# A state-space block's step tables: which engine does which side job at which of 32 scan steps

## The chip, the core and the metric

The kernel runs on one core of a Trainium2 chip. The time is the device time of one execution in microseconds. Five engines work side by side, each through its own instructions in program order, and wait for each other through semaphores: PE (matmuls and transposes), DVE (vector), ACT (activation functions, copies with scale and bias), POOL (vector, no access to PSUM) and SP, which only issues DMAs.

## The reference

The input x has 2 x 2048 tokens of 256. Three blocks follow each other, each behind a layer norm: a mixture of experts (8 experts, top 2, capacity 640), a Mamba block with an MLP, and the same mixture of experts again. The change touches the middle block alone:

```python
xz = einsum('btd,ed->bte', xn, in_proj_w);  x_in, z = split(xz, 2)        # 512 each
x_conv = silu(sum(conv_w[:, k] * x_pad[:, k:k + t, :] for k in range(4)) + conv_b)
x_dbl = einsum('bte,fe->btf', x_conv, x_proj_w)                          # 64 + 16 + 16
dt = softplus(einsum('btr,er->bte', dt_low, dt_proj_w) + dt_proj_b)
# for each t:  h = h * exp(dt_t * A) + (dt_t * u_t) * B_t;   y = sum over s of h * C_t
y = (ys + x_conv * D) * silu(z);   x = x + y @ out_proj_w.T
x = x + square(relu(rmsnorm(x) @ c_fc_w.T)) @ c_proj_w.T
```

## The kernel before

The middle block (function mamba) works on 8 chunks of 512 tokens. Channels are on the partitions: 512 channels are 4 tiles of 128. The recurrence over time is DVE's scan instruction, one for each of the 4 tiles and 16 states, 64 to a chunk. A *turn* is the recurrence of one chunk k: 32 steps n, of which the first 16 belong to channel tiles 0 and 1, the last 16 to tiles 2 and 3; a step does one state for two tiles.

What a step costs each engine:
- SP (line 1012) loads the rows of B and of C of this state, spread over all partitions, 256 KB each, into one of 4 buffers. It runs up to 4 steps ahead.
- ACT (line 1284, recorded as L1155) writes the decay exp(dt A) into PSUM, two steps ahead, once the products and the masked copy of the step before the last are done.
- POOL (line 1367) writes dB = (dt u) B for both tiles into one of 2 buffers. It waits for the scans of step n-2 (line 1366) and for B.
- DVE does the two scans (line 1460), the products with C (line 1467) and a masked copy of the last column (line 1476). At n % 4 == 1 POOL does the second product (line 1356), two steps later.
- PE (line 1146) adds the products into the output banks, by transposes that accumulate; a step counts as read only then.

Twice per turn DVE multiplies the sum by SiLU(z), the *gate* (line 1444): behind the scans of step 16, for tiles 0 and 1, and behind the scans of step 0 of the next turn, for tiles 2 and 3. It waits for ACT's SiLU and for PE's transposes of all 16 steps.

Beside this, one turn carries the *front* of chunk k+1 (norm, transposes T, in_proj x and z, convolution c, x_dbl xp, dt) and the *back* of chunk k-1 (out projection out, RMS norm, fc, square q, pj), and what is left of chunk k itself. Which engine does what at which step stands in three tables, LATE (chunk k), EARLY (chunk k+1) and BACK (chunk k-1). Each entry gives a step for PE, ACT, DVE and POOL; function items places it behind that step's own work on ACT and POOL, ahead of it on PE. Names of the tables: dt = matmul and the two copies for softplus; sp = its Exp and Ln on ACT, tiles of half a chunk; add = POOL's last part of softplus (L1333); du = dt u on POOL (L1337); sz = SiLU of z; hr, xa = scaled rows and the residual sum; v = rsqrt on POOL. All side jobs share two PSUM banks in the order of their PE steps (RING, BANK), so a job waits until its bank was read.

Three more waits matter. add waits for sp's Ln (line 1332). SP's store of x_dbl's B and C rows (send, line 1014) stands behind the loads of step SEND_AT and waits until ACT has copied xp. The order is fixed in the program: an engine that waits for one entry holds up all that stands behind it. Turn 0 has no back, turn 7 no front; turns 1 to 6 are a loop of three rounds of two. Behind turn 7 the back of chunk 7 runs alone (the *tail*).

Of the kernel before, what the change touches and what calls it, by code (L numbers as in the profile page):

```python
# [768 lines left out]
def mamba(nc, X, C, PS, sums, mamba_w, mamba_c, bc_dram):  # L769
# [8 lines left out]
    with ctx:  # L778
# [25 lines left out]
        hT = sb("hT", [P, DK, CT])  # L804
# [56 lines left out]
        def state(n, j):  # L861
# [5 lines left out]
        _ = None  # L867


        LATE = {  # L870
            ("dt", 2): (0, 1, _, _), ("dt", 3): (3, 4, _, _), ("sp", 1): (_, 6, _, _), ("add", 1): (_, _, _, 10),
            ("du", 1): (_, _, _, 13), ("sz", 0): (_, 15, _, _), ("g", 0): (18, 19, _, _), ("g", 1): (18, 19, _, _),
            ("xn", 0): (_, 30, _, _),
        }
        EARLY = {
            ("xr", 0): (_, 2, _, _), ("T", 0): (4, 5, _, _), ("T", 1): (5, 6, _, _), ("x", 0): (7, 8, _, _), ("x", 1): (8, 9, _, _),
            ("c", 0): (9, 10, _, _), ("c", 1): (10, 11, _, _), ("x", 2): (11, 12, _, _), ("x", 3): (12, 13, _, _), ("c", 2): (13, 14, _, _),
            ("c", 3): (14, 15, _, _), ("silu", 0): (_, 15, _, _), ("z", 0): (17, 18, _, _), ("xp", 0): (19, 20, _, _),
            ("dt", 0): (21, 22, _, _), ("dt", 1): (22, 23, _, _), ("sp", 0): (_, 24, _, _), ("z", 1): (26, 27, _, _),
            ("add", 0): (_, _, _, 28), ("du", 0): (_, _, _, 30), ("z", 2): (29, 30, _, _), ("z", 3): (30, 31, _, _),  # L880
        }
        BACK = {
            ("g", 2): (1, 2, _, _), ("g", 3): (2, 3, _, _),
            ("out", 0): (4, 5, _, _), ("out", 1): (6, 7, _, _), ("sq", 0): (_, 8, _, _), ("v", 0): (_, _, _, 14),
            ("hr", 0): (_, 14, _, _), ("xa", 0): (_, _, _, 16), ("hT", 0): (15, 16, _, _), ("hT", 1): (16, 17, _, _), ("xa", 1): (_, _, _, 18),
            ("fc", 0): (20, 21, _, _), ("fc", 1): (23, 24, _, _), ("fc", 2): (24, 25, _, _), ("q", 0): (_, 25, _, _),
            ("fc", 3): (25, 26, _, _), ("q", 1): (_, 26, _, _), ("pj", 0): (27, 28, _, _), ("pj", 1): (28, 29, _, _),
        }

        RING = sorted((use for table in (LATE, EARLY, BACK) for use in table if table[use][ON_PE] is not None),  # L890
# [56 lines left out]
        def read(use, k):  # L947
            return f_r if in_first(use, k) else b_r[BANK[use]]

        SEND_AT = 26  # L950

        def run(eng, turn, front, back, last_yz):

# [30 lines left out]
        def _(sp):  # L984
# [14 lines left out]
            def load(k, p, s):  # L999

                n = p * DS + s
                for j, landed in ((0, b_in), (1, c_in)):
                    if n >= NBC or not is_first(k):
                        if j == 0:
                            sp.wait_ge(dB_ok, k * STEPS + (n - NBC + 1))
                        else:
                            if on_pool((n - NBC) % STEPS, 1):
                                wait_product(sp, k, n - NBC, 1)
                                sp.sem_inc(c_free, 1)
                            wait_product(sp, k, n - NBC, 0 if on_pool((n - NBC) % STEPS, 1) else 1)  # L1010
                    src = bc_dram[bass.ds(k, 1), j, s:s + 1, :].rearrange("o q t -> (o q) t")
                    sp.dma_start(BC[:, s % NBC, j, :], src.to_broadcast([P, CT])).then_inc(landed[s % NBC], 16)

            def send(k):
                wait_read(sp, k, ("xp", 0))
                sp.dma_start(bc_dram[bass.ds(k, 1), :, :, :].rearrange("o j s t -> (o j s) t"),
                             XD[DR:XPR, :]).then_inc(bc_out, 16)
# [5 lines left out]
            def turn(k, par, has_front, has_back):  # L1023
                sp.wait_ge(bc_out, k * 16 + 16)
                for p in range(PAIRS):
                    for s in range(DS):
                        load(k, p, s)
                        if p * DS + s == SEND_AT and has_front:
                            send(k + 1)
# [456 lines left out]
def build(nc, x, gate, gate_b, b1, b2, w1, w2, mamba_w, mamba_c, out):  # L1486
    ctx = ExitStack()
    with ctx:
        keep = buf_maker(nc, ctx, "keep")
        X = keep("X", [P, TT, D])  # L1490
        C = {
            "whole": ctx, "sems": {},
            "ident": keep("ident", [P, P]), "upper": keep("upper", [P, P], BF16), "onesb": keep("onesb", [P, P], BF16),
            "gate": keep("gate", [P, DK, EXPERTS]), "gb": keep("gb", [P, EXPERTS]), "rank": keep("rank", [P, EXPERTS]),
            "region": keep("region", [P, EXPERTS]), "b1": keep("b1", [P, EXPERTS * FK]),
        }
        PS = ctx.enter_context(nc.psum_tensor("PS", [P, 8, 512], FP32))
        xrows = nc.dram_tensor("xrows", (TOKENS, D + TOPK), FP32, kind="Internal").ap()
        sums = nc.dram_tensor("sums", (TOKENS, D), FP32, kind="Internal").ap()
        setup(nc, C, gate, gate_b, b1)  # L1500
        tokens_to_experts(nc, "0", X, C, PS, xrows, sums, w1, w2, b2, x)
        bc_dram = nc.dram_tensor("bc_rows", (MCH, 2, DS, CT), FP32, kind="Internal").ap()
        mamba(nc, X, C, PS, sums, mamba_w, mamba_c, bc_dram)
        clear(nc, C, ("r", "e"))
        tokens_to_experts(nc, "1", X, C, PS, xrows, out, w1, w2, b2, None)
# [105 lines left out]
```

## Time and profile before

| | |
|---|---|
| three runs | 2106.13, 2115.82, 2117.54 us; median 2115.82 |
| the profiled execution | 2106.13 us, its span 2104.3 us |
| granted TensorE clock, mean | 0.889 of full speed |
| first experts block, to 560 us | DVE busy 371.4 of 560 us |
| middle block, 560 to 1565 us | DVE 911.5, PE 840.9, POOL 787.1, ACT 653.3 of 1005 us |
| second experts block, from 1565 us | DVE 357.3 of 539 us |

The busy times are those of the answer by stretches. The page shows the same in 40 slices, each digit a tenth of the slice (here of 52.6 us):

```profile
DVE  5857676675479999999999999999924776666765
POOL 1246555457377888878788788888610456454555
PEclk8589999998789799999999999997985599999998
```

The turns lie in the slices in which DVE shows 9. In the timelines a row merges neighbouring instructions of one kind; its second number is the time from the first start to the last end, and a bracket gives the idle time before it and what ended that. Engine starts of neighbouring instructions overlap by some tens of nanoseconds. Step n of a turn is said to start where the first of its scans starts.

### The profile page before, as it was taken

What the parts mean: (1) busy time and instruction counts of PE and PEld (TensorE: products, weight loads), DVE (VectorE), ACT (ScalarE), POOL (GpSimd) and SP (SyncE); (2) the same over time, 40 slices, a digit from 0 to 9 for tenths busy, and PEclk for the clock granted to TensorE, in tenths of its full rate; (3) what the DMA queues carried; (4) which work ended last, traced back from release to release, by engine and by line L of the source; (5) the groups of instructions that cost most, each with busy time, mean ns of one, the idle gap of its engine ahead of it and who ended that gap; (6) DMA issues with size and microseconds to landing.
All of it is one profiled execution on the core that took longest, in us unless ns stands there. A gap on an engine that the chain in (4) does not pass through costs nothing. (4 is left out here: it accounts for less than half of the span.)

```text
span 2104.3 us, 36222 instructions
## 1 busy us (share of the span) xinstructions
PE 1711.2 (81%) x10792; PEld 1417.0 (67%) x10793; DVE 1640.2 (78%) x2887; ACT 985.2 (47%) x1603; POOL 1315.4 (63%) x823
## 2 busy tenths in 40 slices
PE   5379898996578798988898798986757298999996
PEld 5279898996245555655565655655537298999996
DVE  5857676675479999999999999999924776666765
ACT  2333332332266577766767676766521433332331
POOL 1246555457377888878788788888610456454555
PEclk8589999998789799999999999997985599999998
DMA  5244343342345444445444545444306234343341
GB/s 191 90 110 103 73 91 80 76 88 39 140 137 162 144 137 154 140 144 151 140 153 141 143 132 158 143 145 155 105 1 200 81 75 97 72 87 70 83 71 24
DMA packets 161024, 238.02 MB, mean 113 GB/s; under 512 B 29370, under 2 KB 85296, under 8 KB 160304
## 3 DMA queue, kind: packets, MB, share of 16 engines
q1 hardware_dynamic: 130096, 198.84, 30.5%
q0 software_dynamic: 30720, 36.53, 10.4%
q8 instruction: 117, 1.92, 0.4%
q14 instruction: 91, 0.75, 0.1%
HBM read 202.57 MB, written 38.34 MB: 114 GB/s over the span
## 5 line engine op out<-in xcount | busy, mean ns | idle before, releaser
L1367 POOL TENSOR_TENSOR m_dB<-m_DTU,m_BC 128x1024 f32<-128x1024 f32 x256 | 602.8, 2360 | 155.4 <-DVE PS L1460 81.8
L1460 DVE TENSOR_TENSOR_SCAN PS<-PS,m_ST,m_dB 128x512 f32<-128x512 f32 x448 | 553.1, 1272 | 33.8 <-POOL m_dB L1367 26.1
L1155 ACT ACTIVATE PS<-m_DT,m_A 128x512 f32<-128x512 f32 x512 | 332.1, 681 | 212.9 <-DVE m_ST L1476 212.0
L1146 PEld LDWEIGHTS PS<-keep_ident,m_G 128*128 128x128 f32 x2048 | 256.4, 151 | 161.0 <-issue 72.4
L1146 PE MATMUL PS<-keep_ident,m_G 128*128 128x128 f32 x2048 | 296.3, 292 | 61.6 <-POOL m_G L1356 40.7
L1467 DVE TENSOR_TENSOR m_G<-PS,m_BC 128x512 f32<-128x512 f32 x448 | 298.0, 672 | 0.0
L605 PE MATMUL PS<-e_xh,e_wh 128*128 128x256 f32 x1008 | 294.1, 292 | 2.9 <-issue 2.6
L662 ACT ACTIVATE e_hh<-e_u 128x512 fp32r<-128x512 f32 x252 | 157.9, 633 | 283.7 <-DVE e_u L718 275.8
L605 PE MATMUL PS<-e_xl,e_wh 128*128 128x256 f32 x1008 | 288.6, 286 | 0.0
L605 PE MATMUL PS<-e_xh,e_wl 128*128 128x256 f32 x1008 | 288.1, 286 | 0.0
L623 PE MATMUL PS<-e_wh,e_hh 128*128 128x256 f32 x1008 | 281.5, 279 | 0.0
L623 PE MATMUL PS<-e_wl,e_hh 128*128 128x256 f32 x1008 | 280.6, 278 | 0.0
L623 PE MATMUL PS<-e_wh,e_hl 128*128 128x256 f32 x1008 | 280.1, 278 | 0.0
L536 POOL DMA_INDIRECT out<-e_ysb,e_six x80 | 133.1, 1664 | 164.2 <-DVE e_ysb L742 146.6
L530 POOL DMA_INDIRECT e_xin<-xrows,e_gix x160 | 198.2, 1239 | 57.6 <-issue 45.3
L536 POOL DMA_INDIRECT sums<-e_ysb,e_six x80 | 135.9, 1699 | 150.8 <-DVE e_ysb L742 133.6
L737 DVE TENSOR_TENSOR e_ysb<-PS,e_b 128x512 f32<-128x512 f32 x80 | 55.2, 690 | 188.1 <-PE PS L623 184.0
L605 PEld LDWEIGHTS PS<-e_xl,e_wh 128*128 128x128 f32 x1008 | 198.3, 197 | 2.7 <-issue 2.7
L605 PEld LDWEIGHTS PS<-e_xh,e_wh 128*128 128x128 f32 x1008 | 197.9, 196 | 0.8 <-DVEq L493 0.4
L605 PEld LDWEIGHTS PS<-e_xh,e_wl 128*128 128x128 f32 x1008 | 197.2, 196 | 0.0
L718 DVE TENSOR_TENSOR e_u<-PS,keep_b 128x512 f32<-128x512 f32 x252 | 170.0, 687 | 30.5 <-PE PS L605 20.1
L623 PEld LDWEIGHTS PS<-e_wl,e_hh 128*128 128x128 f32 x1008 | 189.3, 188 | 0.0
(205 smaller groups left out, 3098.7 us busy)
## 6 DMA issues: line engine op xcount, KB each, us to landing
m_BC<-bc_rows SPq DMA_DIRECT2D x512, 256.0 KB, 3.8
layer_raw<-w SPq DMA_DIRECT2D x64, 512.0 KB
xrows<-r_xn SPq DMA_DIRECT2D x16, 512.0 KB, 4.2
keep_X<-x SPq DMA_DIRECT2D x4, 1024.0 KB, 9.6
sums<-keep_X SPq DMA_DIRECT2D x4, 1024.0 KB, 11.0
out<-keep_X SPq DMA_DIRECT2D x4, 1024.0 KB, 11.2
keep_X<-sums SPq DMA_DIRECT2D x3, 1024.0 KB, 14.0
e_xin<-xrows,e_gix POOLq DMA_INDIRECT x160
```

What stands on the lines that cost most here:

```text
L530: G.indirect_dma_start(out=xin[:, c % CPE, t, :], out_offset=None, in_=xrows, in_offset=column(gix, c, t), bounds_check=last_token, oob_is ...
L536: G.indirect_dma_start(out=sums, out_offset=column(six, c, t), in_=ysb[:, c % CPE, t, :], in_offset=None, compute_op=ALU.add, bounds_check ...
L605: last = M(PS[:, B_S1 + pair, m * CH:(m + 1) * CH], a, r, start=(n == 0), stop=(n == len(terms) - 1))
L623: last = M(PS[:, B_Y + c % 2, t * D:(t + 1) * D], a, r, start=(n == 0), stop=(n == len(terms) - 1))
L662: A(hh[:, c % 2, 2 * pair:2 * pair + 2, :], u[:, pair, :, :], ACT.Relu).then_inc(hh_ok, 1)
L718: V.tensor_tensor(u[:, pair, :, :], PS[:, B_S1 + pair, :].rearrange("p (m c) -> p m c", m=2), b1.unsqueeze(2).to_broadcast([P, 2, CH]), AL ...
L737: V.tensor_tensor(ysb[:, c % CPE, :, :], PS[:, B_Y + c % 2, :].rearrange("p (t d) -> p t d", t=CHT), b2.unsqueeze(1).to_broadcast([P, CHT, ...
L1146: last = M(PS[:, B_Y + j, ts], G[:, n % NG, j, ts], C["ident"][:, :], is_transpose=True, start=False, stop=(s == DS - 1 and a == CTT - 1))
L1155: return nc.scalar.activation(out, in_, func, **kw)
L1367: G_.tensor_tensor(dB[:, s % 2, :, :], DTU[:, es, :], BC[:, s % NBC, 0:1, :].to_broadcast([P, 2, CT]), ALU.mult).then_inc(dB_ok, 1)
L1460: V.tensor_tensor_scan(HS[:, :] if on_pool(n, j) else state(n, j), state(n, j), dB[:, s % 2, j, :], ST[:, s, e:e + 1], ALU.mult, ALU.add). ...
L1467: V.tensor_tensor(G[:, n % NG, j, :], state(n, j), BC[:, s % NBC, 1, :], ALU.mult).then_inc(g_ok, 1)
```

## The change

Entries of the three tables get other step numbers, and the store of B and C goes from behind the loads of step 26 to behind those of step 22. No operation is added or removed. The whole diff:

```diff
@@ -868,23 +868,23 @@
         LATE = {
-            ("dt", 2): (0, 1, _, _), ("dt", 3): (3, 4, _, _), ("sp", 1): (_, 6, _, _), ("add", 1): (_, _, _, 10),
-            ("du", 1): (_, _, _, 13), ("sz", 0): (_, 15, _, _), ("g", 0): (18, 19, _, _), ("g", 1): (18, 19, _, _),
+            ("dt", 2): (0, 1, _, _), ("dt", 3): (3, 4, _, _), ("sp", 1): (_, 6, _, _), ("add", 1): (_, _, _, 8),
+            ("du", 1): (_, _, _, 9), ("sz", 0): (_, 15, _, _), ("g", 0): (18, 19, _, _), ("g", 1): (18, 19, _, _),
             ("xn", 0): (_, 30, _, _),
         }
         EARLY = {
...
-            ("dt", 0): (21, 22, _, _), ("dt", 1): (22, 23, _, _), ("sp", 0): (_, 24, _, _), ("z", 1): (26, 27, _, _),
-            ("add", 0): (_, _, _, 28), ("du", 0): (_, _, _, 30), ("z", 2): (29, 30, _, _), ("z", 3): (30, 31, _, _),
+            ("z", 1): (20, 21, _, _), ("dt", 0): (21, 22, _, _), ("dt", 1): (22, 23, _, _), ("z", 2): (23, 24, _, _),
+            ("sp", 0): (_, 24, _, _), ("add", 0): (_, _, _, 26), ("du", 0): (_, _, _, 27), ("z", 3): (28, 29, _, _),
         }
         BACK = {
             ("g", 2): (1, 2, _, _), ("g", 3): (2, 3, _, _),
-            ("out", 0): (4, 5, _, _), ("out", 1): (6, 7, _, _), ("sq", 0): (_, 8, _, _), ("v", 0): (_, _, _, 14),
-            ("hr", 0): (_, 14, _, _), ("xa", 0): (_, _, _, 16), ("hT", 0): (15, 16, _, _), ("hT", 1): (16, 17, _, _), ("xa", 1): (_, _, _, 18),
-            ("fc", 0): (20, 21, _, _), ("fc", 1): (23, 24, _, _), ("fc", 2): (24, 25, _, _), ("q", 0): (_, 25, _, _),
-            ("fc", 3): (25, 26, _, _), ("q", 1): (_, 26, _, _), ("pj", 0): (27, 28, _, _), ("pj", 1): (28, 29, _, _),
+            ("out", 0): (4, 5, _, _), ("out", 1): (6, 7, _, _), ("sq", 0): (_, 9, _, _), ("v", 0): (_, _, _, 11),
+            ("hr", 0): (_, 13, _, _), ("xa", 0): (_, _, _, 14), ("hT", 0): (15, 16, _, _), ("hT", 1): (16, 17, _, _), ("xa", 1): (_, _, _, 16),
+            ("fc", 0): (24, 25, _, _), ("fc", 1): (25, 26, _, _), ("q", 0): (_, 26, _, _), ("fc", 2): (26, 27, _, _),
+            ("fc", 3): (27, 28, _, _), ("q", 1): (_, 28, _, _), ("pj", 0): (29, 30, _, _), ("pj", 1): (30, 31, _, _),
         }
@@ -947,7 +947,7 @@
-        SEND_AT = 26
+        SEND_AT = 22
```

DVE's own order is the same in both. The banks of the side jobs still alternate; z 1 has bank 0 as before, z 2 bank 1, z 3 bank 0.

Below, what stands in a row on POOL in turn 0, steps 8 to 13, where m_dB is dB, m_G the product, m_DT<-m_DT,m_sp is add and m_DTU is du. Before, from dB of step 8:

```order
L1367 TENSOR_TENSOR m_dB<-m_DTU,m_BC 128x1024 x3
L1333 TENSOR_TENSOR m_DT<-m_DT,m_sp 128x1024
L1367 TENSOR_TENSOR m_dB<-m_DTU,m_BC 128x1024
L1356 TENSOR_TENSOR m_G<-m_HS,m_BC 128x512
L1367 TENSOR_TENSOR m_dB<-m_DTU,m_BC 128x1024 x2
L1337 TENSOR_TENSOR m_DTU<-m_DT,m_U 128x1024
```

Now, from the same dB:

```order
L1367 TENSOR_TENSOR m_dB<-m_DTU,m_BC 128x1024
L1333 TENSOR_TENSOR m_DT<-m_DT,m_sp 128x1024
L1367 TENSOR_TENSOR m_dB<-m_DTU,m_BC 128x1024
L1337 TENSOR_TENSOR m_DTU<-m_DT,m_U 128x1024
L1367 TENSOR_TENSOR m_dB<-m_DTU,m_BC 128x1024 x2
L1356 TENSOR_TENSOR m_G<-m_HS,m_BC 128x512
```

add went ahead of dB(9) and dB(10), du ahead of dB(10) to dB(13). The same engine at the end of turn 0, before, from dB(28):

```order
L1367 TENSOR_TENSOR m_dB<-m_DTU,m_BC 128x1024
L1333 TENSOR_TENSOR m_DT<-m_DT,m_sp 128x1024
L1367 TENSOR_TENSOR m_dB<-m_DTU,m_BC 128x1024 x2
L1337 TENSOR_TENSOR m_DTU<-m_DT,m_U 128x1024
L1367 TENSOR_TENSOR m_dB<-m_DTU,m_BC 128x1024
L1356 TENSOR_TENSOR m_G<-m_HS,m_BC 128x512
```

Now, from dB(24):

```order
L1367 TENSOR_TENSOR m_dB<-m_DTU,m_BC 128x1024 x3
L1333 TENSOR_TENSOR m_DT<-m_DT,m_sp 128x1024
L1367 TENSOR_TENSOR m_dB<-m_DTU,m_BC 128x1024
L1356 TENSOR_TENSOR m_G<-m_HS,m_BC 128x512
L1337 TENSOR_TENSOR m_DTU<-m_DT,m_U 128x1024
L1367 TENSOR_TENSOR m_dB<-m_DTU,m_BC 128x1024 x4
L1356 TENSOR_TENSOR m_G<-m_HS,m_BC 128x512
```

add now stands between dB(26) and dB(27), and du behind the product that POOL has anyway between dB(27) and dB(28). On SP, the loads of B and C (line 1012) and the store of x_dbl (line 1016) in turn 0:

```order
-L1012 DMA m_BC<-bc_rows 128x512 x54
+L1012 DMA m_BC<-bc_rows 128x512 x46
 L1016 DMA bc_rows<-m_XD 32x512
-L1012 DMA m_BC<-bc_rows 128x512 x10
+L1012 DMA m_BC<-bc_rows 128x512 x18
```

The store went from behind 27 steps' loads to behind 23 steps' loads.

## Rows read from the trace of the kernel before

**Rows 1.** Timeline of DVE in turn 2: start, duration (us), engine, line, operation, idle before.

```profile
853.83 1.27 DVE L1460 TENSOR_TENSOR_SCAN PS<-PS,m_ST,m_dB 128x512 f32<-128x512 f32 x1
...
856.84 2.45 DVE L1460 TENSOR_TENSOR_SCAN PS<-PS,m_ST,m_dB 128x512 f32<-128x512 f32 x2
```

**Rows 2.** Waits of DVE from 580 to 1530 us: in total, times, longest.

```profile
DVE m_YT L1444 <- ACT m_SZ L1155: 15.5, 8, 3.3
...
DVE PS L1460 <- issue: 7.8, 2, 3.9
...
DVE m_YT L1444 <- PE PS L1146: 0.7, 1, 0.7
```

**Rows 3.** Timeline of POOL in turn 2: dB(8), dB(10), add, product of step 9.

```profile
846.02 2.37 POOL L1367 TENSOR_TENSOR m_dB<-m_DTU,m_BC 128x1024 f32<-128x1024 f32 x1
...
852.74 2.37 POOL L1367 TENSOR_TENSOR m_dB<-m_DTU,m_BC 128x1024 f32<-128x1024 f32 x1 [1.26 <-DVE PS L1460]
...
855.06 2.37 POOL L1333 TENSOR_TENSOR m_DT<-m_DT,m_sp 128x1024 f32<-128x1024 f32 x1
...
859.71 1.27 POOL L1356 TENSOR_TENSOR m_G<-m_HS,m_BC 128x512 f32<-128x512 f32 x1
```

**Rows 4.** Timeline of ACT: Exp and Ln of step 6 in turns 0, 2, 3, 7.

```profile
616.51 2.13 ACT L1155 ACTIVATE m_sp<-m_sp 128x1024 f32<-128x1024 f32 x2
...
848.36 2.13 ACT L1155 ACTIVATE m_sp<-m_sp 128x1024 f32<-128x1024 f32 x2
...
968.82 2.13 ACT L1155 ACTIVATE m_sp<-m_sp 128x1024 f32<-128x1024 f32 x2
...
1435.88 2.13 ACT L1155 ACTIVATE m_sp<-m_sp 128x1024 f32<-128x1024 f32 x2
```

**Rows 5.** Timeline of DVE: step 9 starts in turns 0, 3 and 7.

```profile
622.92 1.28 DVE L1460 TENSOR_TENSOR_SCAN PS<-PS,m_ST,m_dB 128x512 f32<-128x512 f32 x1
...
972.63 1.27 DVE L1460 TENSOR_TENSOR_SCAN PS<-PS,m_ST,m_dB 128x512 f32<-128x512 f32 x1
...
1439.60 1.28 DVE L1460 TENSOR_TENSOR_SCAN PS<-PS,m_ST,m_dB 128x512 f32<-128x512 f32 x1
```

**Rows 6.** Timeline of DVE: the gate at step 16 of turns 2, 3 and 7.

```profile
883.27 1.22 DVE L1444 TENSOR_TENSOR m_YT<-PS,m_SZ 128x1024 f32<-128x1024 f32 x1 [1.64 <-ACT m_SZ L1155]
...
1003.72 1.23 DVE L1444 TENSOR_TENSOR m_YT<-PS,m_SZ 128x1024 f32<-128x1024 f32 x1 [3.29 <-ACT m_SZ L1155]
...
1467.85 1.23 DVE L1444 TENSOR_TENSOR m_YT<-PS,m_SZ 128x1024 f32<-128x1024 f32 x1 [0.44 <-ACT m_SZ L1155]
```

**Rows 7.** Timelines of turn 2: Exp and Ln of step 24; step 27 starts.

```profile
912.91 2.13 ACT L1155 ACTIVATE m_sp<-m_sp 128x1024 f32<-128x1024 f32 x2
...
918.77 2.45 DVE L1460 TENSOR_TENSOR_SCAN PS<-PS,m_ST,m_dB 128x512 f32<-128x512 f32 x2
```

**Rows 8.** Turn 2: copy of x_dbl, store, step 23 starts; loads' time to landing, 880 to 915.

```profile
899.85 0.59 ACT L1155 ACTIVATE m_XD<-PS 96x512 f32<-96x512 f32 x1 [0.74 <-PE PS L1088]
...
907.33 0.35 SPq L1016 DMA_DIRECT2D bc_rows<-m_XD  x1
...
904.90 2.46 DVE L1460 TENSOR_TENSOR_SCAN PS<-PS,m_ST,m_dB 128x512 f32<-128x512 f32 x2
...
DMA to landing us min/median/max: 3.1/3.7/4.9
```

**Rows 9.** Turn 2: matmuls of one pj; turn 7: second square, step 29, transposes, last gate.

```profile
928.60 3.62 PE L1115 MATMUL PS<-m_MW,m_TH 128*128 128x256 f32 x16
...
1504.84 1.06 ACT L1155 ACTIVATE m_TH<-m_TH 128x1024 f32<-128x1024 f32 x1
...
1510.58 1.28 DVE L1460 TENSOR_TENSOR_SCAN PS<-PS,m_ST,m_dB 128x512 f32<-128x512 f32 x1
...
1517.72 3.91 PE L1146 MATMUL PS<-keep_ident,m_G 128*128 128x128 f32 x32
...
1521.72 1.23 DVE L1444 TENSOR_TENSOR m_YT<-PS,m_SZ 128x1024 f32<-128x1024 f32 x1 [0.81 <-issue]
```

## The prediction

> **What bounds the kernel now.** I read the page first: its slices show DVE at nine tenths or more through the middle stage and lower outside it, so only there can a change of the step tables act. Then the list of waits of DVE in that stage, then the timelines of the four engines side by side, for one turn at a time.
>
> In the stage DVE does the same thing 256 times: two scans, two products with C (one on some steps, where POOL has the other), a masked copy. A step lasts 3.01 us where POOL has the second product [rows 1] and 3.62 us elsewhere: steps 23 to 26 of turn 2 take 918.77 - 904.90 = 13.87 [rows 7, 8], one of them the short kind. In all that time DVE idles for the gate's SiLU, 15.5 us over eight turns, 7.8 us at the two returns of the loop and 0.7 us for PE [rows 2]; the rest is under a microsecond. So DVE is the bound, an operation moved on another engine can gain only out of those 15.5 us, and whatever makes DVE wait inside a turn is a loss in full. The reader is to look for one thing: does the move make DVE wait for POOL (dB), for SP (the rows of B), or for PE (the gate)?
>
> How far POOL may be late: dB of step n may start when the scans of step n-2 are done, 2.5 us after step n-2 starts, and must be there when step n starts, 6.6 to 7.2 us after step n-2 starts. It takes 2.36 us, 2.32 from start to start [rows 3]. So about 2.3 us of slack at a time, and POOL issues in program order: what stands between two dB, waits included, comes out of that slack.
>
> **Term A: add and du of the second half, from steps 10 and 13 to 8 and 9.** In turn 2 step 9 starts at 853.83 and step 10 at 856.84 [rows 1]. ACT ends the Exp and Ln that `add` needs at 848.36 + 2.13 = 850.49 [rows 4]. Before, `add` stood behind dB(10) and found it done (855.06, no idle [rows 3]). Now it stands behind dB(8), which is done at 848.4 [rows 3], and POOL waits: add 850.55, dB(9) 852.87 to 855.2. Step 9 wanted it at 853.83: DVE waits 1.5. Then du follows at 855.2, dB(10) 857.5 to 859.9; step 10 would start at 855.3 + 3.0 = 858.3: another 1.6. Sum 3.1. In turn 3 the Ln ends at 970.95 and step 9 starts at 972.63: add 971.0, dB(9) done 975.7, 3.1, then 1.6, sum 4.7. In turn 7: 1438.01 against 1439.60, sum 4.9. In turn 0 (no back half): 618.64 against 622.92, sum 2.2 [rows 4, 5].
>
> Part of this is given back. At step 16 DVE waits for the SiLU of z anyway: 1.64 us in even, 3.29 us in odd turns [rows 6]. That time is set by PE, which works without a pause from `out` to the c of step 14 and delays ACT behind it; PE's order there stays. A DVE that comes 3.1 or 4.7 us later waits only the 0.44 that is left where nothing but ACT's own chain counts (turn 7 [rows 6]): the gate moves by 3.1 - 1.64 + 0.44 = 1.9, and by 4.7 - 3.29 + 0.44 = 1.9. POOL's product for step 9 now comes 2.4 us later and pushes PE by about 1 us; it is still ahead of DVE then. So A = 2.2 (turn 0) + 6 x 1.9 + 4.9 (turn 7, no reserve) = 18.5. Bounds: 0, if the Ln came a dB earlier, to 2.2 + 3 x 3.1 + 3 x 4.7 + 4.9 = 30.5, nothing given back. I take 18.5.
>
> **Term B: add and du of the next chunk's first half, from 28 and 30 to 26 and 27.** The Exp and Ln stay at step 24, and z 2 is now copied ahead of them (0.48 us). Before: start 912.91, end 915.04 [rows 7]; now 915.5. dB(26) starts 2.5 us after step 24 (918.77 - 3.62 - 3.01 - 3.62 = 908.52) and is done at 913.4; `add` waits until 915.6, dB(27) 917.9 to 920.3; step 27 wanted it at 918.77 [rows 7]: 1.6. At step 27 POOL also has its product for step 25 (1.27 [rows 3]), and then du: dB(28) starts at 920.2 + 1.25 + 2.3 = 923.75, done 926.1; step 28 would start at 920.35 + 3.61 = 923.96: another 2.2. Sum 3.8 in each of seven turns with a next chunk, with no reserve behind: B = 26.6. Low bound: no wait for the Ln, only the heap add, product, du against the slack: 1.2 x 7 = 8. High: both operations and half the Ln naked, 4.7 + 1 each, 40.
>
> **Term C: the store of B and C from step 26 to 22.** SP must wait until ACT has copied x_dbl, 899.85 + 0.59 = 900.44 [rows 8]. At step 26 that was long past. At 22 SP stands there from about 892 and with it everything behind: B for step 23. It now goes out after the store, whose own issue takes 0.35 us [rows 8], at about 901.1, and such a load needs 3.1 to 4.9 us, in the middle 3.7 [rows 8]: it lands at 904.8, dB(23) ends at 907.2, step 23 wanted it at 904.90 [rows 8]: 2.4. Seven times: C = 16.8; by the shortest and the longest landing 12.6 and 25.
>
> The Trainium skill, in "DMA: Bandwidth & Descriptors", section "Anatomy of one DMA — SWDGE (gpsimd) path", fits a transfer as 2.0 us and its bytes at 436 GB/s. An estimate by it for 256 KB is 2.6 us, C would be about 9, and the load would be nearly hidden; the trace's shortest is 3.1 us on this SP queue, and it decides.
>
> **Term D: fc and pj later, z 2 and z 3 earlier.** At a turn's end PE now has both `pj` at steps 29 and 30. pj 0 needs the second square: it ends at 1505.9, 2.55 us after step 27 started (1510.58, step 29, less two steps), and will end as long after step 29 starts. From there PE in a row: pj 0 4.3 (3.62 for 16 matmuls, and the two ahead of them), a step's transposes 0.9, pj 1 4.3, two steps' transposes 1.8 [rows 9]: done 13.9 us after step 29 started (2.55 + 4.3 + 0.9 + 4.3 + 1.8). The gate behind the next turn's first scans is reached after 3.0 + 3.6 + 3.6 + 2.4 = 12.6: a wait of 1.4 at four turn ends (at the two returns of the loop the 3.9 us cover it [rows 2]): 5.6. z 3 no longer ends late in turn 0, where the gate waited 0.7 for PE: -0.7. The last gate started at 1521.72 [rows 9]; now 1510.58 + 13.9 = 1524.5: 2.8, on the path, since the tail hangs on it. D = 7.7; bounds 0 (PE's reserve holds) and 17 (half of the 3.62 us more at each of five ends, if PE's clock is at its lower level for part of them). hr one step earlier frees ACT 1.7 us ahead of the SiLU, but A has used that wait up. In the tail q 0 now stands ahead of fc 2; ACT still waits for PE's last fc: nothing.
>
> **Sum.** 18.5 + 26.6 + 16.8 + 7.7 = 69.6 us. The profiled execution took 2106.13, 2104.3 of it span, so 2175.7. The median of the three is 9.7 above it; I take half of that: 2180.
>
> **Rivals.**
> 1. POOL's two terms stand, SP and PE hide theirs (loads land early enough, PE catches up): 2106 + 45 + 5 = 2156. For it: PE and SP both idle often. Against: each has less slack here than its term costs.
> 2. Only the heap counts: ACT's Ln is ready in time and terms A, C, D vanish: 2106 + 8 + 5 = 2119. Against it: `add` would have to find the Ln done, and the rows have it end after dB(8) and dB(26).
> 3. Faster: hr at step 13 instead of 14 takes 1.7 us from ACT ahead of the SiLU. If dB is never late, the gate's wait shrinks by 1.2 in three turns (to 0.44) and 1.7 in three, 8.7, and 0.7 in turn 0: 2106 - 9 + 5 = 2102. It decides if the Ln ends 2.1 us earlier against DVE than in these rows. In turn 0 it does nearly, in no other turn. PE's chain is also only 0.2 us behind the SiLU.
> 4. Worse: PE idles at each new wait, and its clock falls from 2.4 to 1.2 GHz. For it: the granted clock is under 1 in most slices of the page already. Against: PE's chains are mostly full. With D at its high bound and the long landings: 2106 + 18.5 + 26.6 + 25 + 17 + 5 = 2198.
>
> Chances: forecast 0.62, rival 1 0.18, rival 2 0.07, rival 3 0.04, rival 4 0.09. The range 2142 to 2202 leaves out rivals 2 and 3 and a little of each end. About 0.5% is what a measurement of this kernel can tell from no change; faster 0.03, within 0.03 (rival 3 in part, and an A and B that shrink to nothing), slower 0.94.
>
> **What would show it.** DVE gets a new releaser in its list of waits: POOL's dB, of 1.5 to 3.1 us at steps 9 and 10 (16 waits) and 27 and 28 (14 waits), together near 65 us, and at step 23 (7 waits) 2.4 us each, near 17. POOL waits for ACT's m_sp 15 times in the turns, where it did not once. The waits for m_SZ fall from 15.5 to 8 x 0.44 = 3.5. The gate waits for PE 1.4 us at four turn starts. The stage outside the turns keeps its length. If DVE's waits for dB stay under 10 us in all, the forecast is wrong in its main step; if they appear only at steps 9, 10, 27, 28, term C was wrong.

## The result, and the profile after

The changed kernel takes 2188.65 us (median of four, 2187.09 to 2190.24), the kernel before on the same chip 2110.98 (median of four, 2104.26 to 2117.54): 1.0368 times as long, 95% interval 1.0327 to 1.041. The forecast was 2180, its range 2142 to 2202. The profiled execution took 2187.2 us against 2106.13, so 81.1 us are to be placed.

The page of after, its row of slices for VectorE (DVE) and the one for TensorE's (PE's) granted clock: DVE drops from nines to a mix of sevens, eights and nines in the middle stage, and the granted clock loses some of its nines there:

```profile
DVE  4857676765498989978889888989944757666675
PEclk8589999997887999989899899989687589999998
```

The list of waits of DVE from 590 to 1617 us (in total, times, longest) answers to [rows 2]. The first wait for POOL's dB, 26.9 us, is the start of the stage and was there before (26.1); the other 36 are new, 87.0 us. One more wait of this kind, 1.5 us at step 10 of turn 7, the list puts down to ACT:

```profile
DVE PS L1460 <- POOL m_dB L1367: 113.9, 37, 26.9
DVE m_YT L1444 <- issue: 8.3, 2, 6.7
DVE PS L1460 <- issue: 7.0, 2, 3.6
DVE m_YT L1444 <- PE PS L1146: 5.1, 3, 1.7
DVE m_YT L1444 <- ACT m_SZ L1155: 3.8, 8, 0.5
DVE PS L1460 <- ACT PS L1155: 2.5, 3, 1.5
```

POOL's own list shows what held dB up: the loads of B (12 times; seven of them, 45.4 us, are dB of step 23, behind the store, and the other five are short), and `add` (line 1333) for ScalarE's (ACT's) softplus, 15 times where it was none before:

```profile
POOL m_dB L1367 <- DMA m_BC<-bc_rows: 50.2, 12, 7.9
POOL m_DT L1333 <- ACT m_sp L1155: 47.7, 15, 5.1
```

One turn on DVE's timeline (start, duration, engine, line, operation, and in brackets the idle time before it with what ended it), the waits of turn 1 from step 23 to turn 2 step 16. They come at the steps 23, 27, 28, then at the gate behind the turn's start, at 9 and 10, and at the gate of step 16, which waits only 0.49:

```profile
803.69 2.47 DVE L1460 TENSOR_TENSOR_SCAN PS<-PS,m_ST,m_dB 128x512 f32<-128x512 f32 x2 [4.17 <-POOL m_dB L1367]
...
820.03 2.47 DVE L1460 TENSOR_TENSOR_SCAN PS<-PS,m_ST,m_dB 128x512 f32<-128x512 f32 x2 [2.38 <-POOL m_dB L1367]
...
825.87 2.47 DVE L1460 TENSOR_TENSOR_SCAN PS<-PS,m_ST,m_dB 128x512 f32<-128x512 f32 x2 [2.13 <-POOL m_dB L1367]
...
843.92 1.23 DVE L1444 TENSOR_TENSOR m_YT<-PS,m_SZ 128x1024 f32<-128x1024 f32 x1 [1.71 <-PE PS L1146]
...
877.21 1.29 DVE L1460 TENSOR_TENSOR_SCAN PS<-PS,m_ST,m_dB 128x512 f32<-128x512 f32 x1 [3.07 <-POOL m_dB L1367]
...
881.84 2.47 DVE L1460 TENSOR_TENSOR_SCAN PS<-PS,m_ST,m_dB 128x512 f32<-128x512 f32 x2 [1.53 <-POOL m_dB L1367]
...
907.13 1.23 DVE L1444 TENSOR_TENSOR m_YT<-PS,m_SZ 128x1024 f32<-128x1024 f32 x1 [0.49 <-ACT m_SZ L1155]
```

From the first scan to the last gate, the stretch of the turns, it was 930.1 us before (591.6 to 1521.7) and is 1023.2 (592.5 to 1615.7): 93.0 more. By the terms of the prediction:

| term | where DVE waits | forecast, us | after, us |
|---|---|---|---|
| A | steps 9 and 10: 33.8 in eight turns, less 11.7 that the gate of step 16 waits less (15.5 to 3.8) | 18.5 | 22.1 |
| B | steps 27 and 28, seven turns: 15.3 and 14.9 | 26.6 | 30.2 |
| C | step 23: 2.25, 4.17, 4.14, 2.43, 4.10, 2.54, 4.82 | 16.8 | 24.5 |
| D | gate at turn starts: 1.71, 1.72, 1.71, 1.61, less 0.7 in turn 0; last gate 6.68 against 0.81 | 7.7 | 11.9 |
| rest | DVE's own busy time in the stretch +4.0 (905.7 to 909.7), two waits for ACT at step 8 +1.0, returns of the loop -0.7 | 0 | 4.3 |

Row sums: 69.6 forecast, 93.0 found. What lies outside the turns gives 11.9 back: the first scan comes 0.9 us later, and from DVE's first operation of the second experts block to the end of the span it takes 526.6 us instead of 539.1. That part's instructions are the same. In its routing stage the 128 matmuls of line 391 (min/median/max in ns, then first and last) ran partly at another clock, before:

```profile
L391 PE MATMUL PS<-keep_gate,r_xnT x128: 221/361/361, 1580.7 to 1617.6; 128*128 128x8 f32 x128
```
and after:

```profile
L391 PE MATMUL PS<-keep_gate,r_xnT x128: 175/256/362, 1674.3 to 1699.7; 128*128 128x8 f32 x128
```

The sums by window for the same stretches (length, busy time of each engine, then PEclk, the granted clock), before:

```profile
1580.70:1617.60 36.90, 36.90 (x177) 36.90 (x176) 13.34 (x48) 8.54 (x14) 3.40 (x2) 0.50 0.72 237
```

and after:

```profile
1674.30:1699.70 25.40, 24.90 (x178) 24.81 (x176) 13.35 (x48) 8.56 (x14) 3.41 (x2) 0.77 0.56 186
```

At 0.50, the lower level of 1.2 GHz, the stage lasts 36.9 us; where part of it is granted 2.4 GHz (0.77 in the mean) 25.4. That is 11.5 of the 12.5. 256 and 361 ns are the two values that this median takes in all twelve profiles of this study, and the second block lasted 536 to 540 us in the five with 361 and 523 to 530 in the seven with 256. It goes with no edit: it is 361 in the kernel before and in four edits that leave that part alone. There is one profile of each kernel, so whether a kernel keeps its speed from one execution to the next is not shown; the 29 executions of the kernel before that stand beside four of the experiments range from 2088.88 to 2118.56 us. The part ahead of the turns varies as well: over the twelve profiles the first scan starts between 584.5 and 596.3 us. So the stretch of the turns is what compares profiles; the time as a whole carries some 12 us of this.

### The profile page after: what moved, and what is told of

Same layout as the page of the kernel before. It is cut to its first block and busy times, and to the rows that moved or that the text cites. A ratio compares the mean times of both kernels' runs of the same rounds, so it can differ in the third digit from the quotient of the medians.

```text
span 2185.4 us, 36222 instructions
## 1 busy us (share of the span) xinstructions
PE 1737.4 (79%) x10792; PEld 1426.0 (65%) x10793; DVE 1644.4 (75%) x2887; ACT 987.6 (45%) x1603; POOL 1316.2 (60%) x823
## 5 line engine op out<-in xcount | busy, mean ns | idle before, releaser
L1146 PEld LDWEIGHTS PS<-keep_ident,m_G 128*128 128x128 f32 x2048 | 264.4, 155 | 221.8 <-POOL m_G L1356 92.6
L1146 PE MATMUL PS<-keep_ident,m_G 128*128 128x128 f32 x2048 | 310.0, 299 | 113.1 <-POOL m_G L1356 83.4
```

Source lines behind the costliest of these rows:

```text
L1146: last = M(PS[:, B_Y + j, ts], G[:, n % NG, j, ts], C["ident"][:, :], is_transpose=True, start=False, stop=(s == DS - 1 and a == CTT - 1))
```

## The experiments

Each of the first four does one term of the prediction alone, on the kernel before. "Stretch" is again from first scan to last gate, against 930.1; it comes from one profile of each kernel. The ratio is that of the times, with its 95% interval. The diffs are shortened to the entries that change.

### Term A alone

```diff
-("add", 1): (_, _, _, 10), ("du", 1): (_, _, _, 13)
+("add", 1): (_, _, _, 8),  ("du", 1): (_, _, _, 9)
```

> Only add and du of the second half move, from steps 10 and 13 to 8 and 9 (term A alone on the kernel before). Theory (POOL waits for the Ln in front of dB, and the gate's reserve at step 16 gives back what it held): DVE waits for dB at steps 9 and 10 in all 8 turns, 33 to 34 us in all, waits for m_SZ fall from 15.5 to about 3.8; the stretch from the first scan to the last gate, 930.1 us before, grows by about 20, the time by 18 to 22. Rival (the waits at step 23 that were 4.1 to 4.8 in four turns after the whole change come from A too, since PE has lost its time at the gate): no wait for dB at step 23 here, since the loads are not held up. Rival (nothing given back): 30 or more.

Measured: 2126.23 us (median of 4), ratio 1.0103, 1.005 to 1.0156. Stretch 955.1, +24.9. DVE's waits from 590 to 1560:

```profile
DVE PS L1460 <- POOL m_dB L1367: 58.6, 17, 25.2
DVE m_YT L1444 <- ACT m_SZ L1155: 3.8, 8, 0.5
```

Less the start's 25.2, steps 9 and 10 waited 33.4 us, and the gate's wait fell from 15.5 to 3.8: 21.7 net, as in the whole change (22.1). The other 3.2 us of the stretch are 1.6 more at the two returns of the loop and 1.6 more of DVE's busy time. Nothing waits at step 23, 27 or 28. The reserve at the gate was given back once, as said, and cannot be given back twice.

### Term B alone

```diff
-("add", 0): (_, _, _, 28), ("du", 0): (_, _, _, 30)
+("add", 0): (_, _, _, 26), ("du", 0): (_, _, _, 27)
```

> Only add and du of the next chunk's first half move, from steps 28 and 30 to 26 and 27 (term B alone). Theory: two waits of DVE for dB in each of 7 turns, steps 27 and 28, 1.6 to 2.4 and 2.1, together 26 to 30 us, and nothing gives them back: the time grows by 26 to 30. Rival (part of it is absorbed at the next turn's gate or at the loop's return): below 20.

Measured: 2131.69 us, ratio 1.0099, 1.0063 to 1.0135. Stretch 958.5, +28.3. Of the 46.3 us of waits for dB 24.3 are the start; the rest is 22.0 in seven turns, each like this one (DVE, turn 1, steps 27 and 28), and the gates' waits for ACT grew from 15.5 to 19.3:

```profile
812.43 2.47 DVE L1460 TENSOR_TENSOR_SCAN PS<-PS,m_ST,m_dB 128x512 f32<-128x512 f32 x2 [0.97 <-POOL m_dB L1367]
...
818.28 2.47 DVE L1460 TENSOR_TENSOR_SCAN PS<-PS,m_ST,m_dB 128x512 f32<-128x512 f32 x2 [2.14 <-POOL m_dB L1367]
```

In the whole change step 27 waits 1.9 to 2.5 instead of 1.0. There z 2's copy stands on ACT between the decay of step 26 and the Exp, and waits for PE. In turn 1 of the changed kernel, on ACT:

```profile
812.61 0.60 ACT L1155 ACTIVATE m_SZ<-PS 128x512 f32<-128x512 f32 x1 [0.85 <-PE PS L1074]
...
813.11 2.14 ACT L1155 ACTIVATE m_sp<-m_sp 128x1024 f32<-128x1024 f32 x2
```

0.85 of waiting and 0.50 from the copy's start to the Exp's are 1.35, about the difference between the turn's 2.38 and 1.0. The forecast had the 0.5 alone. So 8 us of B's 30.2 (step 27 waits 15.3 in the whole change and 6.9 here) belong to B together with the move of z 2.

### Term C alone

```diff
-        SEND_AT = 26
+        SEND_AT = 22
```

> Only the store of B and C goes from step 26 to 22 (term C alone). After the whole change DVE waited at step 23 for 2.3 to 2.5 us in turns 0, 3 and 5 and 4.1 to 4.8 us in turns 1, 2, 4 and 6, 24.5 in all, where 2.4 each was forecast. Theory 1 (the longer ones are an effect of A and the rest: PE reaches xp later once DVE's wait at the gate is used up): alone, seven waits of about 2.4, 17 us. Theory 2 (the loads themselves land later in those turns): again 24 us with the same pattern.

Measured: 2133.19 us, ratio 1.0108, 1.0071 to 1.0145. Stretch 962.7, +32.6. Step 23 waited 2.24, 2.54, 2.46, 4.32, 4.11, 4.41, 4.78: two lengths, and their cause was not in the expectation. PE's projection of x_dbl, of which ACT's copy, the store and the loads wait, takes either of two times. Turn 2 and turn 3, on PE:

```profile
906.20 3.67 PE L1088 MATMUL PS<-m_U,m_MW 128*96 128x512 f32 x8 [2.08 <-ACT m_TH L1155]
...
1031.23 5.37 PE L1088 MATMUL PS<-m_U,m_MW 128*96 128x512 f32 x8 [2.09 <-ACT m_TH L1155]
```

ACT's copy of x_dbl behind it, and POOL's dB of step 23, in the same two turns:

```profile
909.99 0.60 ACT L1155 ACTIVATE m_XD<-PS 96x512 f32<-96x512 f32 x1 [0.74 <-PE PS L1088]
...
1036.72 0.59 ACT L1155 ACTIVATE m_XD<-PS 96x512 f32<-96x512 f32 x1 [2.44 <-PE PS L1088]
```
```profile
915.21 2.35 POOL L1367 TENSOR_TENSOR m_dB<-m_DTU,m_BC 128x1024 f32<-128x1024 f32 x1 [5.51 <-DMA m_BC<-bc_rows]
...
1042.10 2.34 POOL L1367 TENSOR_TENSOR m_dB<-m_DTU,m_BC 128x1024 f32<-128x1024 f32 x1 [7.38 <-DMA m_BC<-bc_rows]
```

The two lengths are PE's clock. The sums by window over the same two projections (length, busy time of each engine, then the granted clock, as above) have it at 1.00 of full speed in turn 2 and at 0.68 in turn 3:

```profile
906.20:909.87 3.67, 3.67 (x10) 1.52 (x11) 3.67 (x6) 1.74 (x3) 2.36 (x1) 1.00 0.00 0
...
1031.23:1036.60 5.37, 5.37 (x10) 2.01 (x11) 5.37 (x9) 1.74 (x3) 2.36 (x1) 0.68 0.00 0
```

5.37 - 3.67 = 1.70 later on PE is 1.70 more of waiting on ACT (2.44 - 0.74) and 1.87 on POOL. The loads are not what differs. Five go out within 2 us behind the store. The first of them is the one that dB waits for, and it lands after 3.7 us in turn 2 and 3.9 in turn 3; the four behind it take 5.0 to 5.7 and 5.0 to 5.5. dB starts 915.21 - 910.59 = 4.6 us after the copy of x_dbl was there, where the forecast had 4.4.

The stretch grew by more than the 24.9 us at step 23. The other 7.7 are small: DVE waits 2.3 for ACT's decay at steps 8 and 9, 2.2 more for the SiLU and 0.9 more for PE at the gates, 0.7 more at the returns of the loop, and is busy 1.6 longer.

### The rest alone (term D)

```diff
-("z", 1): (26, 27), ("z", 2): (29, 30), ("z", 3): (30, 31), ("sq", 0): 8, ("v", 0): 14, ("hr", 0): 14, ("xa"): 16 and 18
-("fc", 0..3): (20, 23, 24, 25), ("q"): 25 and 26, ("pj"): (27, 28), (28, 29)
+("z", 1): (20, 21), ("z", 2): (23, 24), ("z", 3): (28, 29), ("sq", 0): 9, ("v", 0): 11, ("hr", 0): 13, ("xa"): 14 and 16
+("fc", 0..3): (24, 25, 26, 27), ("q"): 26 and 28, ("pj"): (29, 30), (30, 31)
```

> All other moves of the change and none of A, B, C: z 1 to 3 earlier, sq and the four fc, q, pj later, v, hr, xa earlier (term D alone). Theory: DVE waits for PE 1.7 us at four turn starts (6.8), no longer 0.7 in turn 0, and the last gate starts 3 to 6 us later; hr earlier takes 0.2 to 1.7 us off the gate's wait in some turns, since A is not there to use it up: the time grows by 6 to 11. Rival (PE's queue is not late without A to C, which made it so): within 3 us.

Measured: 2117.07 us (median of 10), ratio 1.0037, 1.0014 to 1.006. Stretch 944.8, +14.7. DVE's waits:

```profile
DVE PS L1460 <- POOL m_dB L1367: 35.4, 15, 26.0
DVE m_YT L1444 <- PE PS L1146: 9.9, 9, 1.7
DVE m_YT L1444 <- issue: 7.2, 2, 5.6
DVE m_YT L1444 <- ACT m_SZ L1155: 0.9, 2, 0.4
```

The costs that were expected: the gates at turn starts wait 1.72, 1.71, 1.71 for PE and 1.61, and the last gate 5.6. One that no term had: POOL's dB is late by 9.4 us in 14 places, at steps 12 and 14 of turns 1 to 7, where `v` (1.2 us on POOL) now stands in front of dB(12), in three turns behind a wait for ACT. Another 1.9 are waits for ACT's decay at steps 8 and 9.

At the gate of step 16 DVE waits 10 us less: 0.9 for ACT and 4.7 for PE, where it was 15.5. Rival 3 had a gain of 9 there, from `hr` a step earlier. It is not shown here. The 11.2 us of new waits at steps 8 to 14 stand ahead of the same gate, in the same turns, and a DVE that comes later finds more of its inputs ready; together with them DVE waits 16.8 us up to the gate, where it was 15.5. In turn 3 alone it is clearly less (1.3 against 3.3), in turns 5 to 7 more. No experiment moved `hr` by itself. In the whole change A's waits use the same reserve, and steps 12 and 14 do not wait.

The end of the last turn is the step of D that was too small. PE in turn 7 of the changed kernel, the transposes and matmuls of the first `pj` and the matmuls of the second:

```profile
1601.33 2.05 PE L1112 MATMUL PS<-keep_X,keep_ident 128*128 128x512 f32 x2 [1.85 <-issue]
...
1603.17 5.50 PE L1115 MATMUL PS<-m_MW,m_TH 128*128 128x256 f32 x16
...
1610.24 3.62 PE L1115 MATMUL PS<-m_MW,m_TH 128*128 128x256 f32 x16
```

The 16 matmuls of the first `pj` take 5.50, those of the second 3.62, and the two transposes ahead of them 2.05 and 1.02. Ahead of the first PE had idled 1.85, ahead of the second it had not; the granted clock over the first, with its transposes, is 0.62, over the second 1.00. The trace of the kernel before had this already, in the same turn 7 (with 2.04 for the transposes ahead), while the forecast took its 3.62 from turn 2:

```profile
1507.83 4.86 PE L1115 MATMUL PS<-m_MW,m_TH 128*128 128x256 f32 x16
```

### Terms A and C together

```diff
-("add", 1): (_, _, _, 10), ("du", 1): (_, _, _, 13), SEND_AT = 26
+("add", 1): (_, _, _, 8),  ("du", 1): (_, _, _, 9),  SEND_AT = 22
```

> Terms A and C together on the kernel before: add and du of the second half at 8 and 9, the store at 22. Alone they lengthened the stretch from first scan to last gate by 24.9 and 32.6 us. Theory (independent but for the reserve at the gate): 55 to 58. Theory on the waits at step 23: they are 2.2 to 2.6 us where PE ran the xp matmuls in 3.67 us and 4.1 to 4.8 where it ran them in 5.37, at the lower clock, whatever A does; so each of the seven waits follows its own turn's xp matmuls. Rival (A makes PE late): all of turns 1 to 6 over 4 us, with xp matmuls at 3.67 too.

Measured, one profiled run of 2146.32 us: stretch 983.2, +53.1, where the two alone had 24.9 and 32.6 and 55 to 58 was expected. Step 23 waited 3.88, 4.20, 4.38, 4.11, 4.26, 2.85, 4.77. PE's projection in turn 5:

```profile
1291.87 3.67 PE L1088 MATMUL PS<-m_U,m_MW 128*96 128x512 f32 x8 [2.08 <-ACT m_TH L1155]
```

It took 5.37 in six turns and 3.67 in turn 5, the one with the short wait. The place in the program and the wait ahead of it (2.08) are the same, and which turns are slow differs from profile to profile. In the kernel before it was 5.37 in two turns of seven, 4 and 6, and cost nothing, since nothing waited for x_dbl until step 26. In A alone, where DVE does not wait at step 23 at all, it was 5.37 in all seven.

### The factors where the Ln is ready

```diff
-("add", 1): (_, _, _, 10), ("du", 1): (_, _, _, 13)
+("add", 1): (_, _, _, 9),  ("du", 1): (_, _, _, 10)
```

> The kernel before with add and du of the second half at steps 9 and 10 (before 10 and 13, changed kernel 8 and 9). The two still stand one step apart, as crowded as in the changed kernel, but add now comes after dB(9), 851.5 in turn 2, when the Ln (850.5) is done. Theory (the wait for the Ln in front of dB is the larger part): no wait at step 9 in any turn; du in front of dB(11) puts it at most 0.4 us late, and the gate's reserve takes that in: time within 0.3% of the kernel before, stretch of the turns plus 0 to 4 us. Rival (it is the crowding of two operations of 2.36 us): about as slow as A alone, plus 20 to 25.

Measured: 2104.35 us (median of 10), ratio 0.9997, 0.997 to 1.0025. Stretch 932.3. DVE's waits for dB beyond the start (24.9) are 4.8 us in eight, all at step 11, the gate's for ACT 11.2: what one gained the other gave. `add` and du stand as close to each other as in A; they are one step later and cost nothing. So most of A's price is the wait for the Ln in front of dB; POOL's heap, two operations one step apart, costs 4.8 us here.

### The store at step 24

```diff
-        SEND_AT = 26
+        SEND_AT = 24
```

> The kernel before with the store at step 24 instead of 26 (changed kernel 22). SP then holds back the loads for step 25, not 23, until ACT has copied xp, 2.2 to 3.9 us after step 21 starts; the load lands 4 us later, before dB(25) may start (7.2 us + 2.5 after step 21 starts). Theory (the cost is a threshold: nothing as long as the load lands before POOL is free for it): no wait for dB anywhere, time as before. Rival (any earlier store costs in proportion, half of C): plus 8 to 12 us.

Measured: 2109.51 us (median of 10), ratio 1.0006, 0.9983 to 1.003. Stretch 930.7, and one wait for dB, 2.37, beyond the start; it stands at a return of the loop, where DVE had idled 3.8 before. Two steps are 6.6 us more for the same copy and loads, and the whole of C is gone: C is a threshold, not a price by the step.

### The gate a step later

The reserve of 15.5 us at the gate is the largest idle time of DVE within the turns of the kernel before, so two edits go for it. The first puts step 17's scans ahead of the gate:

```diff
-                        if n == DS:
+                        if n == DS + 1:
                             gated(k, 0, par)
```

> The kernel before with the first half's gate on DVE behind step 17 instead of step 16. Theory: the SiLU and PE's chain then have 3.0 us more, so the wait for m_SZ falls from 15.5 us to under 2, and PE, which waits for the gate before it starts tiles 2 and 3, has enough reserve in steps 17 to 31 to catch up: faster by 10 to 13 us, about 0.5%. Rival (PE becomes the bound: it cannot read the products of steps 16 and 17 until the gate, so xp, dt and the second half's chain come 3 us later and DVE waits for PE or for dB behind): same time or slower, with new waits of DVE at steps 19 to 22 or at the turn's end.

Measured: 2107.9 us (median of 12), ratio 1.0004, 0.9979 to 1.0029. Stretch 936.4, +6.2. DVE's waits:

```profile
DVE PS L1460 <- ACT PS L1155: 16.3, 10, 2.9
DVE m_YT L1444 <- ACT m_SZ L1155: 1.5, 4, 0.4
```

The wait for the SiLU is gone (1.5) and 16.3 us of waits for ACT stand in its place, one step on: ACT has the decay of step 18 behind the same SiLU, and 15.4 of the 16.3 us are at step 18. The expectation had PE there as the rival; it was ACT.

### The copies of dt 3 one step earlier

The second goes for the cause. PE waits at step 4 for ACT's copies of dt 3, and from there its work runs without a pause to the SiLU's input.

```diff
-("dt", 3): (3, 4, _, _)
+("dt", 3): (2, 3, _, _)
```

> The kernel before with one entry of its table changed: the matmuls of dt 3 are read on ScalarE and VectorE at steps 2 and 3 instead of 3 and 4. Theory: TensorE's out 0 at step 4 waits for ScalarE's copies of dt 3, 1.1 us in even turns and 3.4 us in odd ones, and from there its chain of out and z blocks runs without a break to the gate at step 16, where VectorE waits. With the copies a step earlier the chain starts some 1.2 us earlier in even turns and up to 3 us in odd ones: VectorE's gate waits fall from 15.5 us in eight to 4 to 5 us, the stretch of the turns from 930 to about 920, the time by 8 to 11 us (0.4 to 0.5%). Rival 1: ScalarE's steps 2 and 3 get late by the copies; VectorE waits for the decay at steps 3 to 5 by as much, the gate's waits fall, and the time stays within 0.2%. Rival 2: TensorE's out blocks wait for something else at step 4 (the cores' states, a buffer), the gate's wait stays at 15 us, and the time stays.

Measured: 2096.6 us (median of 6, 2086.9 to 2104.12) against 2113.44: ratio 0.9913, 0.9884 to 0.9942, faster than both kernels. Stretch 919.6, -10.5. DVE's waits from 590 to 1520:

```profile
DVE m_YT L1444 <- ACT m_SZ L1155: 4.8, 8, 1.1
DVE m_YT L1444 <- PE PS L1146: 1.4, 2, 0.7
```

The wait for the SiLU fell from 15.5 [rows 2] to 4.8, the 4 to 5 that was expected. PE at step 4 of turn 3, before:

```profile
960.83 2.07 PE L1112 MATMUL PS<-m_XP,keep_ident 128*128 128x512 f32 x2 [3.35 <-ACT m_sp L1155]
...
962.70 4.37 PE L1115 MATMUL PS<-m_MW,m_TH 128*128 128x256 f32 x16
```

and with the edit:

```profile
960.03 1.04 PE L1112 MATMUL PS<-m_XP,keep_ident 128*128 128x512 f32 x2
...
960.91 3.62 PE L1115 MATMUL PS<-m_MW,m_TH 128*128 128x256 f32 x16
```

The idle 3.35 us are gone, and the same 18 matmuls take 4.7 instead of 6.4, at a granted clock of 1.00 instead of 0.73: behind the wait the clock was at its lower level for a part of them. The Trainium skill says in "TensorE: Matmul & The Clock Gate", section "HAM oscillation — how this bites in real kernels", that a long wait between blocks of matmuls lets the engine fall back to its lower clock, so that the next block starts slow. These rows agree: 3.35 us idle, then 6.4 us for what otherwise takes 4.7.

The time fell by more than the stretch: 16.8 us in the medians against 10.5 in one profile, and that profile has the slow second routing stage (second block 539.3) and the slowest time of its six. Where the other 6 us come from was not measured.

### The same entry in the changed kernel

```diff
-("dt", 3): (3, 4, _, _)
+("dt", 3): (2, 3, _, _)
```

> The changed kernel with the same one entry: dt 3 at steps 2 and 3. Theory: the entry only moves time out of VectorE's waits at the gate, and the changed kernel has 3.8 us of those left in eight, 0.5 us each, beside 5.1 us of waits for TensorE's z matmul at the gates of four turn starts. The waits for the factors and the products at steps 9, 10, 23, 27 and 28 are set by ScalarE's softplus, by z2's copy and by the projections xp and are not touched. So the stretch of the turns stays within 3 us of the changed kernel's 1023.2 and the time within 0.2% of its 2188.65 us, 3.6% above the kernel before. Rival: ScalarE's softplus (sp 1 at step 6) or the chain from xp gets earlier in odd turns with the earlier copies, the waits at steps 9 and 10 shrink by up to 2 us a turn, and the stretch falls by 8 us or more, to 1015.

Measured: 2172.5 us (median of 4), ratio to the kernel before 1.028, 1.0235 to 1.0325. Stretch 997.6, 25.6 less than the changed kernel's. The theory fell and the rival, which had 8 us or more, was right and still small. DVE's waits, 590 to 1617:

```profile
DVE PS L1460 <- POOL m_dB L1367: 94.3, 38, 27.0
```

Step 9 waited 21.6 us in eight turns and now 3.9 (0.4 to 1.0 each); step 10 still 1.5 each, since dB(9) still leaves POOL no slack for du. Step 23 went from 24.5 to 21.1, with the projection at 5.3 to 5.4 us in two turns instead of four, and the last gate from 6.68 to 3.89. PE in turn 2 of the changed kernel, the transposes and matmuls of `out 0`:

```profile
862.26 1.52 PE L1112 MATMUL PS<-m_XP,keep_ident 128*128 128x512 f32 x2 [3.35 <-ACT m_sp L1155]
...
863.58 4.95 PE L1115 MATMUL PS<-m_MW,m_TH 128*128 128x256 f32 x16
```

ACT in turn 2, the copy of `out 0`, in the changed kernel:

```profile
868.57 0.60 ACT L1155 ACTIVATE m_XP<-PS 128x512 f32<-128x512 f32 x1 [3.23 <-PE PS L1115]
```

and with dt 3 early:

```profile
864.91 0.60 ACT L1155 ACTIVATE m_XP<-PS 128x512 f32<-128x512 f32 x1 [1.13 <-PE PS L1115]
```

ACT waited 3.23 for PE's `out 0` and now 1.13, and Exp and Ln stand behind that copy; they start 1.7 us after it in both. So the Ln was late because PE was, and PE because it had waited 3.35 us for the copies of dt 3 and then ran `out 0` in 4.95; with dt 3 early it does not wait there and takes 3.62.

## Why the prediction came out as it did

**The bound and the mechanism.** DVE was the bound, each named wait appeared at its step, and DVE gave nothing back elsewhere. POOL waited for m_sp 15 times, as said. The four terms done alone add up to 24.9 + 28.3 + 32.6 + 14.7 = 100.5, the whole change to 93.0: they add up nearly. The times say the same with less sharpness: 1.03, 0.99, 1.08 and 0.37% alone, 3.5% in all, against 3.68% for the whole. The sum of 69.6 was 23.4 too small for the turns, each of the four terms was too small, and 11.9 of that was hidden by what lies outside the turns, above all the second experts block, which the prediction took as unchanged. It missed there: its instructions are the same, but PE's clock in it was not. So that 2180 came within 9 us of 2188.65 is in part luck: two misses of opposite sign.

One of the signs that the prediction names doesn't fit its own terms: it has the waits at steps 9, 10, 27 and 28 "together near 65 us", while A without what is given back and B make 30.5 + 26.6 = 57. They measured 64.0, 33.8 and 30.2; that this agrees is luck.

**Term A**, 18.5 against 22.1. Turns 0, 2, 3 and 7 were worked out at 2.2, 3.1, 4.7 and 4.9 and waited 2.01, 4.60, 5.17 and 4.70; the even turns were too small, and turn 1, counted like turn 3, waited only 2.92. The reserve at the gate was taken up just as said: 0.49 or 0.44 left everywhere, where [rows 6] had 1.64 and 3.29. What the working didn't have is why the Ln ends when it ends: it took ACT's 850.49 as fixed, and the place of dt 3's copies moves it by 2 us or more (the last experiment: the wait at step 9 falls from 2.7 us in the mean to 0.5). Rival 2, that the Ln would be ready, was only one step away (the add at 9 costs nothing).

**Term B**, 26.6 against 30.2. Forecast 1.6 + 2.2, measured 1.9 to 2.5 and 2.13. The second wait is right to 0.1. The first missed what z 2's copy waits for PE, 0.85; alone, without that copy ahead of the Exp, it is 1.0.

**Term C**, 16.8 against 24.5, the term most mis-sized. The step that was mis-sized is ACT's copy of x_dbl "at 900.44", read from one turn in which PE's projection took 3.67. It took 5.37 in two other turns of the same trace and in four of the changed kernel, and then the wait is 4.1 to 4.8 instead of 2.4. In the turns with 3.67 the forecast's 2.4 stood: 2.25, 2.43, 2.54. The high bound, 25, which came from the longest landing, held the value for another reason: the load in question took 3.7 and 3.9 us, the forecast's median, and PE was late. The estimate by the fit of the Trainium skill ("DMA: Bandwidth & Descriptors", section "Anatomy of one DMA — SWDGE (gpsimd) path"), 9 us, was further off: it has 2.6 us for that load.

**Term D**, 7.7 against 11.9. The gate at turn starts: 1.4 forecast, 1.61 to 1.72 measured, and turn 0's 0.7 gone. The end of turn 7: 2.8 forecast, 5.87 more measured, since `pj` 0 took 2.05 + 5.50 and not 4.3; it had taken 2.04 + 4.86 in turn 7 of the kernel before, and the 4.3 came from turn 2. The bound of 17 named just this (PE's clock at its lower level), but the chosen value had it not.

**Rivals.** 1 fell: SP and PE hid nothing. 2 fell: the steps with a wait for the Ln (A and B) are over half of the loss. 3: no gain from `hr` is shown; in D alone the gate waits 10 us less, but 11.2 us of new waits stand ahead of it. 4 was partly right: PE's clock was lower in four projections and the first of the last two `pj`, for about 10 us (C's 7.7 and D's 3). That it fell behind the new waits is not shown: the kernel before has the projection at 5.37 twice and this `pj` at 4.86, without them. The load that counted did not take long. Its 2198 was as far from the result as the forecast.

What stays open: why the projection runs at either speed in turns that look alike to the rows around them, and why the second routing stage does. The projection was at the lower speed in seven turns of A alone and six of A and C, in four of the changed kernel, and in one to four of the others: A may make the slow turns more frequent, and so carry a part of C's price, but one profile of each kernel can't tell.

## What to carry to other kernels

When one engine is busy all the time, the price of a moved operation is what its inputs lack at the new place, read from the time its producer ends, and one step back or forth can be the whole of it: add at 8 costs 22 us, at 9 nothing; the store at 22 costs 25 or more, at 24 nothing. Read the producer's end in every turn, not in one (the trace before had the projection at both speeds), and follow the producer's own wait to its cause before you take its time as fixed: the entry that made the kernel faster (dt 3) was found two engines upstream of the wait that DVE showed.

## What the hardware showed that was not expected

- The same eight projection matmuls take 3.67 or 5.37 us, at a granted clock of 1.00 or 0.68, with the same idle time of 2.08 us ahead of them, and which turns are slow changes from profile to profile.
- Behind an idle time of TensorE of 3.35 us the next 18 matmuls took 1.8 us more than without it (6.4 against 4.7, granted clock 0.73 against 1.00).
- Of five loads of 256 KB that go out within 2 us behind one store, the first lands after 3.7 us and the four behind it after 5.0 to 5.7, against 3.1/3.7/4.9 (min/median/max) for the ones that are issued as buffers come free.
- The second routing stage has two speeds, 221/361/361 and 175/256/362 ns per matmul, worth about 12 us of the whole, and they change between profiles of kernels whose instructions there are the same.
